# Language-model tower on one core: signs as one weight part in the last stage, products in turn, and a rounding on another engine

## The diff under test

The weights of the feed-forward stage are kept as their signs alone, one fp32r part instead of two. The mean absolute values (`alpha`) are applied where PSUM is read: as the per-partition scale of the Gelu for the first product, and as a multiplication with a row `alpha2`, spread over the partitions by a matmul with ones, for the second; the sum into `h` becomes an operation of its own. Each product has two matmuls for each 128 rows of the contraction. TensorE takes two hidden blocks of the next chunk and one output tile of the present one in turn. In both QKV stages the rounding of the second bf16 part moves from VectorE to GpSimd.

```diff
@@ embedding and weights, VectorE
-                    parts = [...]
-                    for n, (sg, w, al) in enumerate(parts):
-                        nc.vector.scalar_tensor_tensor(sg, sg, al, w, ALU.mult, ALU.add).then_inc(eff_done, 1)
-                    for n, (sg, w) in enumerate(both):
-                        nc.vector.tensor_tensor(sg[:], w[:], sg[:], ALU.subtract).then_inc(eff_done, 1)
+                    nc.vector.memset(ones_f[:], 1.0).then_inc(diag_made, 1)
+                    for k in range(KC):
+                        nc.vector.tensor_scalar(alpha_diag[:, k, :], ident[:], alpha[:, HC + k:HC + k + 1], None,
+                                                ALU.mult).then_inc(diag_made, 1)
...
-                    for n in range(len(W_BLOCKS) // 4):
-                        nc.vector.tensor_tensor(w_dst(1, n), ps[:, 4 + n % 4, :], w_dst(0, n).bitcast(F32),
-                                                ALU.subtract).then_inc(wT_lo, 1)
@@ embedding and weights, TensorE and ScalarE
+                    for k in range(KC):
+                        last = nc.tensor.matmul(ps[:, 0, k * P:(k + 1) * P], ones_f[:], alpha_diag[:, k, :],
+                                                start=True, stop=True)
...
+                    nc.scalar.activation(alpha2[:], ps[:, 0, 0:D], ACT.Copy).then_inc(alpha_row, 1)
@@ QKV, both layers
-                        nc.vector.tensor_copy(splits[:, u % 4, 1, :], rest[:, u % 4, :]).then_inc(qk_mid, 1)
...
+                            pool.wait_ge(qk_r, 1 + NF * m + u + 1)
+                            nc.gpsimd.tensor_copy(splits[:, u % 4, 1, :], rest[:, u % 4, :]).then_inc(qk_mid, 1)
                             pool.wait_ge(qk_mid, 1 + NF * m + u + 1)
@@ feed-forward, VectorE
-                            nc.vector.tensor_tensor(h[:, w, :], h[:, w, :], ps[:, 6 + t % 2, 0:D],
-                                                    ALU.add).then_inc(mo_done, 1)
+                        nc.vector.tensor_tensor(scaled[:, w % 4, :], ps[:, 6 + w % 2, 0:D], alpha2[:],
+                                                ALU.mult).then_inc(mo_scaled, 1)
+                        nc.vector.tensor_tensor(h[:, w, :], h[:, w, :], scaled[:, w % 4, :],
+                                                ALU.add).then_inc(mo_done, 1)
@@ feed-forward, ScalarE
-                                                 ACT.Gelu, bias=b1_sb[:, f:f + 1]).then_inc(hid_f, 1)
+                                                 ACT.Gelu, bias=b1_sb[:, f:f + 1],
+                                                 scale=alpha[:, f:f + 1]).then_inc(hid_f, 1)
@@ feed-forward, TensorE
-                            products(ps[:, HB_[f % 4], :], lambda x, k: w1T[x][:, k, f * P:(f + 1) * P],
-                                     lambda x, k: x_hl[x][:, k, c * 512:(c + 1) * 512], KC).then_inc(hid_ps, 1)
+                        for n in range(2 * KC):
+                            k, x = n // 2, n % 2
+                            last = nc.tensor.matmul(ps[:, HB_[f % 4], :], w1T[:, k, f * P:(f + 1) * P],
+                                                    x_hl[x][:, k, c * 512:(c + 1) * 512],
+                                                    start=(n == 0), stop=(n == 2 * KC - 1))
...
-                            products(ps[:, 6 + t % 2, 0:D], lambda x, f: hT[x][:, c % 2, f, t * P:(t + 1) * P],
-                                     lambda x, f: w2T[x][:, f, :], HC).then_inc(mo_ps, 1)
+                        for n in range(2 * HC):
+                            f, x = n // 2, n % 2
+                            last = nc.tensor.matmul(ps[:, 6 + t % 2, 0:D], hT[x][:, c % 2, f, t * P:(t + 1) * P],
+                                                    w2T[:, f, :], start=(n == 0), stop=(n == 2 * HC - 1))
...
-                            hidden(c + 1)
-                        output(c)
+                        for t in range(4):
+                            if c < NCH - 1:
+                                for f in (2 * t, 2 * t + 1):
+                                    hidden(c + 1, f)
+                            if t == 0:
+                                pe.wait_ge(hid_lo, 1 + (c + 1) * HC)
+                            output(c, t)
```

More of the change, by code:

```diff
@@ L123, in lm_tower @@
         rb_sb = sb("rb_sb", [P, NE])
-        w1T = [sb(f"w1T{n}", [P, KC, HC * P], F32R) for n in range(2)]
-        w2T = [sb(f"w2T{n}", [P, HC, D], F32R) for n in range(2)]
+        w1T = sb("w1T", [P, KC, HC * P], F32R)
+        w2T = sb("w2T", [P, HC, D], F32R)
+        alpha = sb("alpha", [P, HC + KC])
+        alpha2 = sb("alpha2", [P, D])
         b1_sb = sb("b1_sb", [P, HC])
@@ L149, in lm_tower @@
         emb_done, h_ready = sem("emb_done"), sem("h_ready")
-        alpha_step, sign_done, eff_done, wT_ps, wT_hi, wT_lo = (
-            sem(n) for n in ("alpha_step", "sign_done", "eff_done", "wT_ps", "wT_hi", "wT_lo"))
+        alpha_step, sign_done, wT_ps, wT_done, diag_made, alpha_ps, alpha_row = (
+            sem(n) for n in ("alpha_step", "sign_done", "wT_ps", "wT_done", "diag_made", "alpha_ps", "alpha_row"))
         st_done, mv_done, sd_done, rsd_done, xn_done, xn_T, xT_done, xlo_done = (
@@ L168, in embed_phase @@
                 sgn_w2 = sb("sgn_w2", [P, KC, HC * P], scope=scope)
-                alpha = sb("alpha", [P, HC + KC], scope=scope)
+                ones_f = sb("ones_f", [P, P], scope=scope)
+                alpha_diag = sb("alpha_diag", [P, KC, P], scope=scope)
                 idf = sb("idf", [P, NT], scope=scope)
@@ L215, in _, with w_dst @@
                             ).then_inc(gathered[t], 16)
-                def w_dst(part, n):
+                def w_dst(n):
                     if n < 4:
-                        return w1T[part][:, n // 2, (n % 2) * 512:(n % 2) * 512 + 512]
-                    return w2T[part][:, 2 * (n - 4):2 * (n - 4) + 2, :].rearrange("p c d -> p (c d)")
+                        return w1T[:, n // 2, (n % 2) * 512:(n % 2) * 512 + 512]
+                    return w2T[:, 2 * (n - 4):2 * (n - 4) + 2, :].rearrange("p c d -> p (c d)")
                 @block.vector
@@ L250, in _ @@
                     for sg, w in both:
-                        nc.vector.tensor_scalar(sg[:], w[:], 0.0, None, ALU.is_gt).then_inc(sign_done, 1)
+                        nc.vector.tensor_scalar(sg[:], w[:], 0.0, None, ALU.is_lt).then_inc(sign_done, 1)
                     for n, (sg, w) in enumerate(both):
                         dve.wait_ge(sign_done, 1 + n + 1)
-                        nc.vector.scalar_tensor_tensor(sg[:], w[:], 0.0, sg[:], ALU.is_lt,
+                        nc.vector.scalar_tensor_tensor(sg[:], w[:], 0.0, sg[:], ALU.is_gt,
                                                        ALU.subtract).then_inc(sign_done, 1)
+                    nc.vector.memset(ones_f[:], 1.0).then_inc(diag_made, 1)
                     dve.wait_ge(alpha_step, 1 + 4)
-                    parts = [(sgn_w1[:, c, :], raw_w1[:, c, :], alpha[:, c:c + 1]) for c in range(HC)] + \
-                            [(sgn_w2[:, k, :], raw_w2[:, k, :], alpha[:, HC + k:HC + k + 1]) for k in range(KC)]
-                    for n, (sg, w, al) in enumerate(parts):
-                        dve.wait_ge(sign_done, 1 + 2 + (1 if n < HC else 2))
-                        nc.vector.scalar_tensor_tensor(sg, sg, al, w, ALU.mult, ALU.add).then_inc(eff_done, 1)
-                    for n, (sg, w) in enumerate(both):
-                        dve.wait_ge(eff_done, 1 + (HC + KC if n else HC))
-                        nc.vector.tensor_tensor(sg[:], w[:], sg[:], ALU.subtract).then_inc(eff_done, 1)
+                    dve.wait_ge(const_made, 1 + 9)
+                    for k in range(KC):
+                        nc.vector.tensor_scalar(alpha_diag[:, k, :], ident[:], alpha[:, HC + k:HC + k + 1], None,
+                                                ALU.mult).then_inc(diag_made, 1)
                     for t in range(NT):
@@ L268, in _ @@
                         nc.vector.bn_stats(stats[:, t, :], h[:, t, :]).then_inc(st_done, 1)
-                    for n in range(len(W_BLOCKS) // 4):
-                        dve.wait_ge(wT_hi, 1 + n + 1)
-                        nc.vector.tensor_tensor(w_dst(1, n), ps[:, 4 + n % 4, :], w_dst(0, n).bitcast(F32),
-                                                ALU.subtract).then_inc(wT_lo, 1)
                 @block.tensor
@@ L298, in _ @@
                                 last.then_inc(emb_done, 1)
-                    pe.wait_ge(eff_done, 1 + HC + KC + 2)
+                    pe.wait_ge(diag_made, 1 + 1 + KC)
+                    for k in range(KC):
+                        last = nc.tensor.matmul(ps[:, 0, k * P:(k + 1) * P], ones_f[:], alpha_diag[:, k, :],
+                                                start=True, stop=True)
+                    last.then_inc(alpha_ps, 1)
+                    pe.wait_ge(sign_done, 1 + 4)
                     for n in range(len(W_BLOCKS) // 4):
                         if n >= 4:
```

(75 more changed lines are left out.)

## The program it belongs to

```python
def _binarize(w):
    alpha = mean(abs(w), axis=1, keepdims=True)
    return w + stop_gradient(alpha * sign(w) - w)

def _L1_ffn_ref(x, w1, b1, w2, b2):          # w1: 1024 x 256, w2: 256 x 1024
    h = einsum('bsd,hd->bsh', x, _binarize(w1)) + b1
    h = gelu(h, approximate=False)
    return einsum('bsh,dh->bsd', h, _binarize(w2)) + b2

h = h + _L1_ffn_ref(_layernorm(h), ...)
```

## Baseline

| what | value |
|---|---|
| time, median of 3 | 1200.51 us |
| the profiled execution's own time | 1201.88 us |
| its span in the profile | 1199.9 us |
| mean granted TensorE clock | 0.865 |
| TensorE busy | 930.4 us (78%) |
| weight loads busy (overlap TensorE) | 531.9 us (44%) |
| VectorE busy | 846.3 us (71%) |
| ScalarE busy | 650.6 us (54%) |
| GpSimd busy | 479.9 us (40%) |
| TensorE busy in 1120 to 1180 us | 60.0 of 60 us |

### One profiled run, no edit

The page is one execution under the profiler, slowest core; times in us unless marked ns, Lnnn a source line. Parts: engine busy times, 40 slices in busy tenths (PEclk is TensorE's granted clock), DMA queues, the critical chain, the costliest instruction groups (busy, mean ns, idle before and its releaser), DMA issues. The chain is left out here.

```text
span 1199.9 us, 17891 instructions
## 1 busy us (share of the span) xinstructions
PE 930.4 (78%) x5667; PEld 531.9 (44%) x5667; DVE 846.3 (71%) x1507; ACT 650.6 (54%) x852; POOL 479.9 (40%) x368
## 2 busy tenths in 40 slices
PE   5877766766766666757999429779998999887999
PEld 4756222222212222644666227434444444346788
DVE  1973899999999999465777485677676776428332
ACT  2533888888888988222333133125554555665451
POOL 5033887887787787114666254600000000004000
PEclk9979587787787877866999759769998999999899
DMA  6226640230330000091222403933124330000001
GB/s 217 91 79 184 106 53 15 39 53 12 41 52 0 0 1 1 1 383 51 89 89 86 145 29 121 207 41 50 30 32 54 54 55 2 2 1 1 14 23 36
DMA packets 46313, 76.19 MB, mean 63 GB/s; under 512 B 7648, under 2 KB 28384, under 8 KB 45856
## 3 DMA queue, kind: packets, MB, share of 16 engines
q1 hardware_dynamic: 41216, 60.80, 22.4%
q0 software_dynamic: 5024, 14.42, 3.7%
HBM read 53.11 MB, written 21.89 MB: 63 GB/s over the span
## 5 line engine op out<-in xcount | busy, mean ns | idle before, releaser
L572 PE MATMUL ps<-stacks 96*128 96x512 bf16 (+7 forms) x768 | 226.8, 373 | 121.0 <-DVE soft_probs L747 106.0
L762 POOL TENSOR_TENSOR soft_probs<-soft_probs 128x1024 f32<-128x1024 f32 x144 | 272.6, 1893 | 73.7 <-DVE soft_probs L747 72.5
L1453 DVE TENSOR_REDUCE mx<-ps 128x1 f32<-128x512 f32 (+3 forms) x384 | 184.2, 549 | 63.8 <-PE ps L1389 55.3
L1436 ACT ACTIVATE probs<-ps 128x1024 f32<-128x1024 f32 (+2 forms) x160 | 148.2, 938 | 125.4 <-PE ps L576 94.8
L572 PEld LDWEIGHTS ps<-stacks 96*128 96x128 bf16 (+1 forms) x768 | 75.1, 107 | 260.1 <-DVE soft_probs L747 190.0
L737 DVE TENSOR_SCALAR soft<-ps 128x1024 f32<-128x1024 f32 x144 | 174.9, 1215 | 16.8 <-PE ps L576 15.1
L747 DVE TENSOR_TENSOR soft_probs<-ps,soft 128x1024 f32<-128x1024 f32 x144 | 175.7, 1220 | 4.7 <-ACT soft L726 3.9
L724 ACT ACTIVATE soft<-soft 128x1024 f32<-128x1024 f32 x144 | 152.0, 1056 | 45.5 <-DVE soft L737 40.5
L726 ACT ACTIVATE soft<-soft 128x1024 f32<-128x1024 f32 x144 | 152.2, 1057 | 4.6
L1386 PE MATMUL ps<-stacks 96*128 96x512 bf16 (+3 forms) x384 | 117.7, 359 | 17.9 <-DVE mx L1453 10.4
L601 PE MATMUL ps<-soft_probs,vg 128*32 128x512 f32 (+3 forms) x768 | 106.4, 650 | 15.7 <-ACT oT L609 10.2
(11 more groups left out here) (196 smaller groups left out, 1441.2 us busy)
## 6 DMA issues: line engine op xcount, KB each, us to landing
stacks<-qk_parts SPq DMA_DIRECT2D x192, 128.0 KB, 5.5
qk_parts<-splits SPq DMA_DIRECT2D x32, 384.0 KB, 2.8
ew<-in_expert_w SPq DMA_DIRECT2D x8, 768.0 KB, 9.5
eb<-in_expert_b SPq DMA_DIRECT2D x1, 3072.0 KB, 20.2
raw_w<-in_w SPq DMA_DIRECT2D x2, 1024.0 KB, 9.7
x_rows<-ffn_xn SPq DMA_DIRECT2D x2, 1024.0 KB, 4.8
ffn_xT<-y_rows SPq DMA_DIRECT2D x8, 256.0 KB, 5.4
ew<-y_rows SPq DMA_DIRECT2D x8, 256.0 KB, 5.6
```

The lines of the kernel that those rows point to most:

```text
L572: last = nc.tensor.matmul(ps[:, first_bank + bank, col:col + cols], stack[0:rows_, 1, j, i * P:(i + 1) * P], stack[0:rows_, 0, j, q0:q0 + ...
L762: nc.gpsimd.tensor_tensor(pr, pr, pr, ALU.mult).then_inc(sq_done, 1)
L1436: nc.scalar.activation(units.filled(probs[:, s % NP], s), units.filled(ps[:, 2 * (s % 2):2 * (s % 2) + 2, :], s), ACT.Exp).then_inc(p_done, 1)
L1453: nc.vector.reduce_max(dst, ps[:, MAX_BANKS[w % 3], 0:keys], AX.X).then_inc(am_done, 1)
```

## A guess before measuring

The prediction took TensorE to set the last stage's time and summed 1200.5 - 26.6 (matmuls) - 0.1 (first chunk's gain against the last tile's cost) - 0.3 (weight preparation) - 4 (QKV), about 1169.5 us, range 1163 to 1177.

## Measured

New time over old: 0.972, so faster.

| what | before | after |
|---|---|---|
| time, median (4 runs each) | 1201.54 us | 1167.99 us (1166.85 to 1168.94) |
| ratio of the times | | 0.972 (95% interval 0.9704 to 0.9737) |
| the profiled execution's own time, its span | 1201.88, 1199.9 us | 1167.53, 1165.5 us |
| mean granted TensorE clock | 0.865 | 0.868 |
| TensorE busy | 930.4 us | 891.8 us |

What follows compares the result with a forecast made beforehand.

Steps and rivals of the forecast that it cites:

- Two matmuls of three, worth 26.6 us: Last stage: each product keeps two matmuls of three; removal is 3 x 3.8 + 4 x 3.8, about 26.6 us.
- TensorE stays the limit, as ScalarE's 11 us for a chunk are below 15: Last stage: ScalarE needs 11 us in a chunk, below TensorE's new 15 us, except in the first chunk.
- The first chunk gives 0.5 us by an earlier first block: Last stage, first chunk: it becomes ScalarE's and gives about 0.5 us by an earlier first block.
- The second vector operation costs 0.4 us at the end: End of the last stage: the last tile gains a second vector operation, costing 0.4 us.
- The weight preparation gives 0.3 us: Weight preparation: about 10 us less VectorE work, hidden behind the embedding; the changed tail saves perhaps 0.3 us.
- The rounding's move gives 4 us in the QKV stages, because parts leave sooner: Both QKV stages: rounding on GpSimd skips VectorE's queue, ScalarE's 14.9 us store wait shrinks; 2 us per layer, 4 in all.
- The danger that was named: QKV stages: GpSimd rounding takes about 2.3 us, paces 32 units at 3.5 us, losing 34 us: 1207 us; slower overall 0.03.
- A lower clock in the first chunk, some 3 us: Last stage, first chunk: milder risk of a lower granted clock as TensorE pauses between blocks, worth some 3 us.

## Review

### Why the prediction was right

The prediction was 1169.5 us with a range of 1163 to 1177; the kernel took 1167.99 us. The main cause of the outcome is the number of matmuls in the feed-forward stage, where TensorE sets the time: 26.3 of the 33.5 us. With only the third matmul put back in the changed kernel the stage took 109.41 instead of 82.76 us, and the whole 1195.8 us; with only the third matmul taken out of the kernel before, the whole took 1178.5 instead of 1201.9 us.

- **Two matmuls of three, worth 26.6 us.** Right, and the last 0.3 us of it by luck. Between the second chunk's first matmul and the end of the last, TensorE took 55.4 us where it took 82.1 before: 26.6 us. A matmul has its old length, 233 to 234 ns for 512 columns and 118 ns for 256, so from start to start a third of the matmuls is worth 26.35 us; the sum used the rows' lengths, which overlap. The lower clock after the pause cost 1.15 us less than before, which the sum did not count, and a new pause of 0.77 us ahead of the last four tiles, where TensorE waits for VectorE's low parts, took most of that back.
- **TensorE stays the limit, as ScalarE's 11 us for a chunk are below 15.** Right with two hidden blocks and one output tile in turn, but a sum of busy times would not have shown what the order does. With whole products in sequence, ScalarE's sum is the same, yet TensorE stood 5.0 us in three pauses for VectorE, which reads the output tiles behind the next chunk's low parts, and the stage took 5.25 us longer. The prediction gave the turns no price; beside the factors they are needed for the full gain.
- **The first chunk gives 0.5 us by an earlier first block.** Missed, it gave nothing: from its first matmul to the second chunk's it takes 16.16 us, before 16.04. The first block was not waiting for its matmuls: ScalarE loads Gelu's table from 1091.56 us for 1.28 us, and the first Gelu starts at 1092.86, as soon as the load is over; before, the load began at 1099.91 and the first Gelu at 1101.21. That the chunk becomes ScalarE's was right. Before, its last four blocks came 1.40 us apart, which is six matmuls of 233 ns; now all blocks come 1.33 us apart, ScalarE's own pace. With the third matmul taken out and no factor in the Gelu, they came about 1.25 us apart and ScalarE's way through the chunk took 10.00 instead of 10.61 us, of which 0.25 us was left at the second chunk's first matmul; with the factor it takes 10.67 us. So the factor, which the sum put at nothing, took back what the shorter product gave there.
- **The second vector operation costs 0.4 us at the end.** Right: 0.45 us from the start of the one to the start of the other. The factor in the Gelu has a price that was left out, 83 ns in each (688 to 771 ns). It stays off TensorE's path from the second chunk on, where ScalarE waits for TensorE, and lies on the path in the first. The Trainium skill, ScalarE: Activation LUTs, "What ACT_TABLE_LOAD costs", states that each per-partition pointer operand adds about 93 ns; the trace is near it, with 83 ns.
- **The weight preparation gives 0.3 us.** Too small, it gave 1.4 us. ScalarE's eight copies now end the stage, at 57.70 us, 0.5 us each; before, VectorE's last remainder had ended at 59.10 us. In three profiles with the new preparation the stage took 57.6 to 59.3 us, in four with the old one 59.4 to 60.5 us. VectorE's busy time in the stage fell by 13.9 us, not 10, and that nearly all of it would count for nothing was right.
- **The rounding's move gives 4 us in the QKV stages, because parts leave sooner.** The mechanism was right, the size too small. In the profile of the changed kernel it is 4.4 us; but these stages vary from run to run, and over four profiles with the rounding on GpSimd they took 118.1 us on average, over two with the old one 124.0 us: 5.8 us. Moved alone it gave 7.7 us. Done on VectorE right after its own remainder, with no engine changed, it gave 10.9 us: it was the place in VectorE's queue, behind the next unit's remainder, that held each part back. The danger that was named, a rounding of 2.3 us on GpSimd, did not come: it takes 0.61 us, with 1.16 us behind it on the same engine, a unit each 1.8 us (the prediction said 1.9, though its own two figures add up to 1.8). VectorE and GpSimd side by side pass a unit each 1.53 us.
- **A lower clock in the first chunk, some 3 us.** It did not come as put: the clock was 1.00 while TensorE paused between the blocks of the first chunk. It fell in the longer pause ahead of the second chunk (6.2 us), about 3 us after TensorE's last matmul, to 0.50, the lower level of 1.2 GHz, and what was left of it cost 1.7 us on the first eight matmuls. The kernel before had the same fall at the same place, in a pause of 2.8 us, and it cost 2.85 us on the 48 matmuls behind it (14.05 against 11.20 us).

The sum had a gain of 31.0 us, 2.5 us less than the 33.5 measured: about 1.1 us in the weight preparation and 1.8 us in QKV too little, less 0.5 us in the first chunk too much. The 2.9 us that layer 1's attention was shorter in the profile are not put down to the change: in seven profiles of seven kernels with the same attention that stage took 322.4 to 325.7 us without regard to what was changed. What moves it was not found.

### What to carry to other kernels

Where TensorE is busy throughout and its matmuls stay as long as they are, removing a third of them is worth a third of that stretch (26.6 of 82.1 us here, and nothing in the first chunk, where ScalarE sets the pace now), until the next engine's chain, in its order and not only in its sum, is reached. Ask which operations of that engine stand ahead of the one that frees TensorE's bank, and place its reads of the second product between the pieces of the first. Look also at what a factor moved into another operation costs that engine, and where that engine sets the pace. A follow-up operation that another engine or a store waits for should stand directly behind its source, not behind the next unit's work: moving one line that way was worth 10.9 us here in the kernel before, against 7.7 us for moving the work to another engine; which of the two is better is within the noise, and the first was not run beside the rest of the change. A stage that varies by 3 us between profiles can't price a change of 4 us from one trace; run the part alone.

### What the runs showed of the hardware

- A cast of 128x512 from float32 to bf16 takes 611 ns on GpSimd and 417 to 428 ns (medians of three kernels) on VectorE; the subtraction with two inputs takes 1164 ns on GpSimd. The Trainium skill, GPSIMD Engine Reference, "3.1 Elementwise — side-by-side cycle accounting", gives about 2.6 cycles per element at 1.2 GHz for two inputs, by an estimate 1.11 us for 512 elements; the trace agrees within 5%, with 1164 ns.
- TensorE's granted clock fell to its lower level inside a pause and not behind it: about 2.1 us after the last matmul in the kernel before (1112.3 to 1114.4 us) and about 3 us after it in the changed one (1100.6 to 1103.6 us). It was back at about 1121.2 and 1110.4 us. So the pause of 6.2 us left less of the lower clock to run through (3.6 us) than the pause of 2.8 us (6.1 us).
